# Eight-core decoder layer: attention's instruction orders dealt anew, and the stages behind attention rebuilt

## The diff under test

The four orders of attention are dealt anew. Behind attention: the layer norm centres its input while GpSimd takes the power, and scales afterwards; for the second norm there is no scaling pass, and the factor rstd goes into the silu, the expert weights, the router's exponent and limits, and a diagonal matrix through which the residual is added to the output's bank. In the mix, exp(k) is taken once and exp(k + u) is a second pair of ScalarE activations; both products with v are on GpSimd; the division is done per half. The router keeps its converted indices and pair sums in PSUM. Its logits are multiplied behind the first term of the first gate tile. Fewer warm-up matmuls are issued.

```diff
 PE_ORDER = words(
-    "kq0@0 kq1@1 bc0@7 kq2@3 bc1@4 kq3@5 bc2@6 ss0@2 gq0@0 v0@3 ss1@1 z0@7 gq1@2 kq4@4 bc3@1 kq5@3 bc4@5 ss2@0 v1@2 "
-    "kq6@6 ss3@1 kq7@0 bc5@5 gq2@7 z1@4 gq3@1 z2@0 ss4@3 gq4@7 bc6@1 z3@5 v2@3 bc7@4 ss5@6 gq5@1 z4@2 ss6@0 vt0@5 "
-    "ss7@2 z5@6 z6@0 gq6@6 v3@2 X32.0@5 X32.1@0 U32.0@7 v4@5 vt1@0 U32.1@4 X64.0@3 gq7@1 v5@7 XU64.0@6 v6@4 v7@0 "
-    "T64.0@3 U64.1@2 z7@1 X128.0@6 T64.1@3 vt2@5 XU128.0@2 vt3@6 W0@3 U128.1@2 W1@1 O0@5 W2@3 O1@2 W3@1 X32.2@6 "
-    "X32.3@3 O2@5 O3@1 U32.2@2 U32.3@6 y0@7 vt4@3 X64.2@5 vt5@2 y1@1 XU64.2@6 o0@7 T64.2@5 U64.3@4 X128.2@6 T64.3@3 "
-    "y2@5 vt6@4 XU128.2@2 o1 W4@6 U128.3@3 W5@1 O4@2 vt7@6 O5@0 W6@5 o2 W7@3 O6@1 y3@4 O7@2 y4@0 o3 y5@5 o4 y6@6 o5 "
-    "y7@3 o6 o7")
+    "kq0@0 kq1@1 kq2@2 kq3@3 bc0@4 kq4@5 bc1@6 ss0@7 v0@0 bc2@2 ss1@1 gq0@4 gq1@6 kq5@7 ss2@3 gq2@1 kq6@0 bc3@2 "
+    "bc4@5 ss3@3 bc5@4 kq7@6 gq3@2 bc6@5 v1@3 z0@6 z1@7 ss4@1 bc7@2 v2@4 z2@0 v3@5 z3@1 vt0@3 v4@6 gq4@2 z4@7 ss5@0 "
+    "z5@1 ss6@7 z6@4 ss7@1 X32.0@4 X32.1@0 gq5@7 gq6@1 U32.0@4 gq7@2 U32.1@0 X64.0@7 v5@4 v6@0 XU64.0@7 v7@1 "
+    "T64.0@2 U64.1@3 X128.0@7 T64.1@5 vt1@2 XU128.0@3 vt2@7 vt3@6 W0@5 U128.1@3 W1@2 O0@5 W2@7 O1@3 z7@2 W3@5 "
+    "X32.2@6 X32.3@7 U32.2@3 O2@5 O3@6 y0@4 vt4@5 U32.3@7 vt5@3 y1@6 X64.2@4 o0@7 XU64.2@6 o1 T64.2@4 U64.3@2 y2@0 "
+    "X128.2@6 T64.3@4 o2 XU128.2@2 y3@0 vt6@4 W4@6 W5@5 O4@3 U128.3@2 vt7@6 O5@1 W6@4 W7@5 O6@3 O7@2 y4@6 o3 y5@1 "
+    "o4 y6@4 o5 y7@0 o6 o7")
 ACT_ORDER = words(
-    "tapk0 gexp0 tapk1 stbl0 tapk2 siluk0 sq0 tapk3 siluk1 sq1 siluk2 tapv0 siluk3 tapk4 sq2 tapk5 ext0 sq3 z0 "
-    "tapk6 siluk4 tapk7 siluv0 sq4 siluk5 ext1 sq5 z1 siluk6 siluk7 tapv1 z2 z3 sq6 z4 sq7 z5 vt0 z6 X32.0 X32.1 "
-    "tapv2 siluv1 tapv3 tapv4 X64.0 ext2 put0 U64.0 X64.1 ext3 T64.0 siluv2 U64.1 siluv3 siluv4 X128.0 T64.1 tapv5 "
-    "U128.0 X128.1 z7 vt2 W0 U128.1 W1 vt3 W2 tapv6 W3 ms0 X32.2 ms1 X32.3 siluv5 ms2 y0 X64.2 put2 U64.2 X64.3 "
-    "siluv6 T64.2 U64.3 X128.2 T64.3 tapv7 U128.2 X128.3 W4 U128.3 siluv7 vt6 ms4 vt7 W7 y3 ms6 y5 y6 y7")
+    "tapk0 gexp0 tapk1 tapk2 stbl0 siluk0 sq0 tapk3 siluk1 sq1 tapk4 siluk2 tapv0 sq2 siluk3 tapk5 sq3 ext0 tapk6 "
+    "siluk4 sq4 tapk7 ext1 siluk5 tapv1 z0 z1 z2 siluv0 z3 sq5 siluk6 sq6 z4 siluk7 siluv1 tapv2 sq7 z5 z6 tapv3 "
+    "X32.0 tapv4 X32.1 ext2 put0 X64.0 put1 ext3 U64.0 X64.1 T64.0 U64.1 X128.0 T64.1 siluv2 siluv3 U128.0 X128.1 "
+    "vt1 W0 vt2 U128.1 W1 tapv5 siluv4 vt3 ms0 W2 W3 X32.2 ms1 tapv6 X32.3 siluv5 tapv7 y1 X64.2 put2 z7 U64.2 "
+    "X64.3 siluv6 T64.2 U64.3 T64.3 X128.2 U128.2 X128.3 W4 W5 siluv7 U128.3 vt7 W6 y3 W7 ms6 ms7 y5 y6")
 DVE_ORDER = words(
-    "mset0 ck0 beta0 ck1 scan0 norm0 scan1 norm1 ck3 bp0 bp1 scan2 scan3 norm2 scan4 ck4 norm3 ck5 bp2 bp3 scan5 "
-    "norm4 ck6 scan6 inv0.0 inv1.0 inv2.0 inv3.0 inv4.0 inv5.0 inv6.0 norm5 inv7.0 norm6 inv8.0 norm7 inv9.0 bp4 "
-    "scan7 bp5 U32.0 bp6 U32.1 vt1 cv3 bp7 cv4 put1 inv0.1 inv1.1 inv2.1 inv3.1 inv4.1 inv5.1 inv6.1 inv7.1 inv8.1 "
-    "inv9.1 O0 O1 cv5 O2 U32.2 O3 U32.3 cv6 vt4 put3 vt5 ms3 y1 cv7 y2 W5 O4 O5 W6 sx3 ms5 O6 O7 y4 ms7 sx7")
+    "ck0 mset0 ck1 scan0 beta0 scan1 norm0 ck3 norm1 scan2 ck4 norm2 bp0 bp1 scan3 scan4 norm3 ck5 bp2 bp3 scan5 "
+    "ck6 scan6 norm4 scan7 inv0.0 inv1.0 inv2.0 inv3.0 inv4.0 inv5.0 inv6.0 inv7.0 inv8.0 inv9.0 norm5 norm6 norm7 "
+    "bp4 bp5 U32.0 U32.1 bp6 bp7 vt0 cv3 cv4 inv0.1 inv1.1 inv2.1 inv3.1 inv4.1 inv5.1 inv6.1 inv7.1 inv8.1 O0 "
+    "inv9.1 O1 cv5 O2 U32.2 O3 y0 U32.3 ms2 cv6 put3 ms3 y2 sx3 vt4 vt5 cv7 vt6 O4 ms4 O5 ms5 sx4 O6 sx5 y4 O7 sx6 "
+    "sx7 y7")
 POOL_ORDER = words(
-    "ck2 diag0 diag1 cv0 diag2 ext0 diag3 ck7 ext1 kn0 diag4 diag5 cv1 diag6 hold0 diag7 cv2 ext2 ext3 hold1 qs0 "
-    "sc0 sx0 sc1 sx1 sc2 kn1 sx2 sc3 sc4 sx4 sc5 sx5 sc6 sx6 sc7")
+    "ck2 diag0 diag1 cv0 diag2 ext0 diag3 ck7 ext1 cv1 hold0 diag4 diag5 kn0 diag6 diag7 cv2 ext2 ext3 qs0 sc0 sx0 "
+    "kn1 sc1 sx1 hold1 sc2 sx2 sc3 sc4 sc5 sc6 sc7")
...
-def layer_norm(v, dve, acc, x, stats, mv, rstd, ln, done, meanwhile=None):
+
+
+def layer_norm(v, dve, acc, x, stats, mv, rstd, ln, done, centered):
 
     v.bn_stats(stats[:], x).then_inc(ln, 1)
     dve.wait_ge(ln, done + 1)
     v.bn_aggr(mv[:], stats[:]).then_inc(ln, 1)
     dve.wait_ge(ln, done + 2)
     v.tensor_scalar(rstd[:], mv[:, 1:2], LN_EPS, None, ALU.add).then_inc(ln, 1)
-    if meanwhile:
-        meanwhile()
-    dve.wait_ge(ln, done + 4)
-    v.tensor_scalar(acc[:], x, mv[:, 0:1], rstd[:], ALU.subtract, ALU.mult).then_inc(ln, 1)
+    v.tensor_scalar(acc[:], x, mv[:, 0:1], None, ALU.subtract).then_inc(centered, 1)
...
+def layer_norm_scale(v, dve, acc, rstd, ln, done, centered, n):
+    dve.wait_ge(centered, n)
+    dve.wait_ge(ln, done + 4)
+    v.tensor_scalar(acc[:], acc[:], rstd[:], None, ALU.mult).then_inc(ln, 1)
...
-WARM_START, WARM_MIX, WARM_NORM, WARM_TOKENS = 5, 12, 5, 1
+WARM_START, WARM_MIX, WARM_NORM = 5, 10, 3
...
+    idxf, pair_sums = tbank[:, D:D + 8], tbank[:, D + 8:D + 8 + NC]
...
-        pe.wait_ge(y_step, 1)
         for k in range(KT):
+            pe.wait_ge(y_step, k + 1)
             last = mm(dbank[:, k * P:k * P + P], num[:, k, :], ident, start=False, stop=(k == KT - 1))
         last.then_inc(y_tr, 1)
...
-        pe.wait_ge(ln, LN2)
+        pe.wait_ge(centered, 2)
         for bank in (hibank, tbank):
             for k in range(KT):
                 last = tr(bank[:, k * S:k * S + S], acc[:, k * P:k * P + P], ident)
             last.then_inc(x_tr, 1)
-        mm(dbank[:, 0:D], ident, acc[:], start=True, stop=False)
-        keep_clock(WARM_TOKENS, ubank[0])
-        pe.wait_ge(x_ev, 1)
-        pe.wait_ge(mix.loaded, 16 * mix.nload)
-        for k in range(KT):
-            last = mm(hbank[1][:, 0:NE], xT[:, k, :], gate[:, k, :], start=(k == 0), stop=(k == KT - 1))
-        last.then_inc(logit_done, 1)
         pe.wait_ge(x_hi, 1)
+
+        def logits():
+            pe.wait_ge(x_ev, 1)
+            pe.wait_ge(mix.loaded, 16 * mix.nload)
+            for k in range(KT):
+                last = mm(hbank[1][:, 0:NE], xT[:, k, :], gate[:, k, :], start=(k == 0), stop=(k == KT - 1))
+            last.then_inc(logit_done, 1)
...
+                if (kind, c) == ("gate", 0) and y == 1:
+                    logits()
...
+            if c == 0:
+                pe.wait_ge(scaling_set, 1)
+                mm(dbank[:, 0:D], scaling[:], acc[:], start=True, stop=False)
...
-        f(by_half(ubank[0]), by_half(kbank), ACT.Exp).then_inc(ek_done, 1)
         f(ek[:, :, 1:], by_half(kbank), ACT.Exp).then_inc(ek_done, 1)
+        for k in range(KT):
+            last = f(ekf[:, k], kbank[:, k * S:k * S + S], ACT.Exp, bias=mix.u[:, k:k + 1])
+        last.then_inc(ekf_done, 1)
...
-        act.wait_ge(route, ROUTE_EXP)
-        f(ex[:], ex[:], ACT.Exp).then_inc(ex_done, 1)
+        act.wait_ge(mx_done, 1)
+        act.wait_ge(ln, LN2)
+        f(ex[:], hbank[1][:, 0:NE], ACT.Exp, bias=mx[:], scale=rstd[:]).then_inc(ex_done, 1)
...
-            f(sg[:, c % 2, 0:n], gbank[c % 2][:, 0:n], ACT.Silu).then_inc(sg_done, 1)
+            f(sg[:, c % 2, 0:n], gbank[c % 2][:, 0:n], ACT.Silu, scale=rstd[:]).then_inc(sg_done, 1)
...
-        layer_norm(v, dve, acc, tbank[:, 0:D], stats, mv, rstd, ln, 0,
-                   meanwhile=lambda: split_lo(dve, v, "gate", 0, 0))
+        layer_norm(v, dve, acc, tbank[:, 0:D], stats, mv, rstd, ln, 0, centered)
+        split_lo(dve, v, "gate", 0, 0)
+        layer_norm_scale(v, dve, acc, rstd, ln, 0, centered, 1)
         split_lo(dve, v, "gate", 0, 1)
...
-        dve.wait_ge(ek_done, 2)
...
-        dve.wait_ge(mix.loaded, 16 * mix.nload)
-        v.tensor_tensor(ekv[:, :, 1:], by_half(ubank[0]), val[:], ALU.mult).then_inc(ekv_done, 1)
         v.tensor_tensor_scan(bbank[:, 0:KT * R], steps, flat(ek), 0.0, ALU.mult, ALU.add).then_inc(scan_done, 1)
+        dve.wait_ge(scan_done, 2)
+        dve.wait_ge(ekf_done, 1)
+        v.tensor_tensor(den[:], ekf[:], by_scan(bbank)[:, :, 0:S], ALU.add).then_inc(den_step, 1)
         dve.wait_ge(ekv_done, 1)
...
-        dve.wait_ge(scan_done, 2)
-        dve.wait_ge(mix.first_set, 1)
+        dve.wait_ge(scan_done, 3)
+        dve.wait_ge(ekvf_done, 1)
+        numbank = by_scan(abank)[:, :, 0:S]
+        v.tensor_tensor(numbank, ekvf[:], numbank, ALU.add).then_inc(num_step, 1)
+        dve.wait_ge(den_step, 1)
         for k in range(KT):
-            v.scalar_tensor_tensor(den[:, k], ek[:, k, 1:], first[:, k:k + 1], by_scan(bbank)[:, k, 0:S], ALU.mult, ALU.add
-                                   ).then_inc(den_step, 1)
-        dve.wait_ge(scan_done, 3)
-        for k in range(KT):
-            v.scalar_tensor_tensor(num[:, k], ekv[:, k, 1:], first[:, k:k + 1], by_scan(abank)[:, k, 0:S], ALU.mult, ALU.add
-                                   ).then_inc(num_step, 1)
-        dve.wait_ge(den_step, KT)
-        v.reciprocal(den[:], den[:]).then_inc(den_step, 1)
-        dve.wait_ge(den_step, KT + 1)
-        dve.wait_ge(num_step, 2)
```

(92 more changed lines are left out.)

## The program it belongs to

```python
# x, ctx: (8, 128, 256); each stage adds to the residual and is layer-normed after it
x = layernorm(x + gated_delta_attention(x))          # 16 key heads, 32 value heads of 128
# ... inside: projections, 4-tap causal conv + silu, l2norm of q and k, decays g, betas,
#     S_t = exp(g_t) S_(t-1) + k_t (v_t - S k_t) beta_t ; o_t = S_t q_t ; rmsnorm(o * silu(z)) @ w_out
# WKV mix: k = x, v = ctx, w = -exp(time_decay), u = time_first; running sums over time
#     y_t = (A + exp(u + k_t) v_t) / (B + exp(u + k_t)) ; A, B <- exp(w) A + exp(k_t) v_t, exp(w) B + exp(k_t)
x = layernorm(x + wkv(x, ctx))
# router: logits = x @ gate.T ; top 4 of sigmoid(logits) ; weights softmax(logits) at those, normalised
# 32 experts of 96 and 16 of 128:  sum_e  (silu(x Wg_e) * (x Wu_e) * cw_e) @ Wd_e
x = layernorm(x + experts(x))
```

## Baseline

| what | us |
|---|---|
| median of 3 runs (lowest, highest) | 202.17 (200.3, 202.34) |
| profiled execution, its own time | 203.39 |
| its span, slowest core (core 2), granted clock 0.983 | 201.3 |
| fastest core (core 0), granted clock 1.000 | 196.2 |
| core 4, granted clock 0.995 | 200.1 |
| PE busy in 0 to 62, 62 to 132.6, 132.6 to 147, 147 to 201.3 us | 59.1, 67.9, 13.6, 49.3 |

### Its profile

One profiled execution on the slowest core, in us unless ns is written; L12 is line 12 of the kernel. 1 busy time (PEld: TensorE's weight loads), 2 busy tenths in 40 slices (PEclk: granted clock), 3 DMA queues, 4 the chain that ended last, 5 costly groups with the idle time before them and its releaser, 6 DMA issues.

```text
span 201.3 us, 5111 instructions; the slowest of 8 cores (196.2 to 201.3 us)
## 1 busy us (share of the span) xinstructions
PE 189.9 (94%) x1950; PEld 166.3 (83%) x1950; DVE 146.5 (73%) x413; ACT 111.9 (56%) x261; POOL 86.8 (43%) x98
## 2 busy tenths in 40 slices
PE   7999999999976999999899999999999999999990
PEld 7899799668656997798778999878798999888880
DVE  0779899798999499898893675148679968982212
ACT  3087286456233497888767455466068668752220
POOL 5108999998597993003941058227520000000001
PEclk9999999999996699999999999999999999999999
DMA  6999996666464146400011212659999999600000
GB/s 161 281 311 326 345 309 206 220 191 170 151 185 134 53 146 186 146 0 7 5 22 63 80 29 67 196 153 278 319 301 348 344 339 339 268 5 0 0 0 26
DMA packets 10535, 33.75 MB, mean 168 GB/s; under 512 B 1168, under 2 KB 1808, under 8 KB 10512
## 3 DMA queue, kind: packets, MB, share of 16 engines
q1 hardware_dynamic: 10512, 33.44, 52.3%
HBM read 33.30 MB, written 0.13 MB: 166 GB/s over the span
## 4 chain that ended last, share of the span: by engine, by line
PE 37%; issue 33%; POOL 17%; DVE 7%; ACT 2%; DMA 2%; POOLq 0%
PE bank L438 7%; PE bank L580 7%; POOL tap_prod L989 5%; PE bank L553 4%; PE bank L561 4%; POOL wr L1230 3%; POOL kq L991 3%; PE bank L568 2%; PE bank L505 2%; DMA head<-in_head 2%; PE bank L515 2%; PE bank L474 2%; PE bank L519 2%; PE bank L502 1%; POOL vv L991 1%
## 5 line engine op out<-in xcount | busy, mean ns | idle before, releaser
L438 PE MATMUL bank<-head,slabs 128*128 128x128 f32 x256 | 34.9, 297 | 0.0
L438 PEld LDWEIGHTS bank<-head,slabs 128*128 128x128 f32 x256 | 33.6, 211 | 1.4 <-DMA slabs<-in_weights 0.6
L1292 PE MATMUL bank<-wr,xr 128*128 128x384 f32 (+1 forms) x144 | 31.4, 367 | 0.0
L1292 PEld LDWEIGHTS bank<-wr,xr 128*128 128x128 f32 x144 | 25.8, 188 | 2.2
L1127 POOL TENSOR_TENSOR rstd<-rstd,powers 128x1 f32<-128x1 f32 x3 | 2.3, 771 | 53.2 <-DVE rstd L1118 53.2
L1446 DVE SCALAR_TENSOR_TENSOR h<-bank,cw,sg 128x96 f32<-128x96 f32 (+1 forms) x48 | 12.4, 321 | 9.1 <-ACT sg L1347 7.5
L809 DVE SCALAR_TENSOR_TENSOR vv<-bank,const,vv 128x127 f32<-128x127 f32 (+2 forms) x60 | 15.8, 340 | 3.1 <-ACT vv L644 3.1
L447 PE MATMUL bank<-slabs,head 128*128 128x512 f32 x32 | 15.1, 601 | 0.0
L580 PE MATMUL bank<-slabs,Y 128*128 128x256 f32 x64 | 15.1, 381 | 0.0
L989 POOL TENSOR_TENSOR tap_prod<-raw,const 128x508 f32<-128x508 f32 (+2 forms) x12 | 13.2, 1103 | 0.6
L1230 DVE TENSOR_TENSOR wr<-more_slabs,wr 128x768 fp32r<-128x768 f32 (+1 forms) x12 | 12.1, 1042 | 1.9 <-ACT wr L1222 1.9
(11 more groups left out here) (192 smaller groups left out, 429.7 us busy)
## 6 DMA issues: line engine op xcount, KB each, us to landing
slabs<-in_weights SPq DMA_DIRECT2D x36, 512.0 KB, 6.1
slabs<-in_weights SPq DMA_DIRECT2D x12, 384.0 KB, 4.1
more_slabs<-in_weights SPq DMA_DIRECT2D x12, 384.0 KB, 9.8
more_slabs<-in_weights SPq DMA_DIRECT2D x8, 512.0 KB, 10.6
head<-in_head SPq DMA_DIRECT2D x1, 248.0 KB, 3.6
const<-in_table SPq DMA_DIRECT2D x1, 227.5 KB, 6.8
late<-in_late SPq DMA_DIRECT2D x1, 176.0 KB, 10.0
acc<-in_x SPq DMA_DIRECT2D x1, 128.0 KB, 9.7
```

What stands on the lines that cost most here:

```text
L438: last = mm(out[:, a * S:a * S + S], w[:, k, a * P:a * P + P], xT[:, k, :], start=(k == 0), stop=(k == KT - 1))
L1292: last = mm(bank[c % 2][:, 0:n], xr[x][:, k, :], w[y][:, k, :], start=(k == 0 and x == y), stop=(k == KT - 1 and x == 1))
```

## Measured

Faster: a run takes 1.1% less time than it did.

The changed kernel takes 199.82 us (median of 13 runs), the kernel before 202.28 us in the same rounds. The ratio of the two is 0.9889, with a 95% interval of 0.9849 to 0.993. The runs of either kernel in which one die ran at a lower clock throughout (216 to 223 us) are left out of the ratio.

A forecast was written before the change was run, and what follows sets the result against it. The prediction took TensorE to bound the kernel nearly everywhere except two places. It summed 1.8 + 1.0 + 2.3 = 5.1 us, less about 0.4 for collisions, to reach 197.5 us, in a range of 194.5 to 200.5.

The forecast's parts named there:

- The inverse starts 1 us earlier, as the ScalarE table load moves behind the first copy of a projection out of PSUM: Before attention's 16-wide inverse: a table load of 1.28 us goes behind the copy, so GpSimd's convolutions start about 1 us earlier.
- Three normalisations leave the inverse, so it gets shorter: Attention's 16-wide inverse: three normalisations of about 0.4 us each leave its middle; with the earlier load it ends some 2 us sooner.
- TensorE's wait of 1.85 us in front of the 32-wide products goes (1.8 us): Attention, behind the 16-wide inverse: the inverse ends sooner, so TensorE's wait of 1.85 us goes, counted as 1.8 us.
- The clock no longer falls behind that wait (1.0 us): Attention, after the wait: the clock loss, about 2 us on the slowest core, goes in most runs; half is counted.
- The 3.78 us that the forecast read from the kernel before: Attention, after TensorE's wait: eight projections were said to take 3.78 us at clock 0.82, where 1.95 is usual.
- The rest of attention stays the same: Attention beyond the inverse, the wait and the clock: it is TensorE's own work and stays the same.
- Behind attention, 2.3 us come through to the end: Chain behind attention, 132.6 to 146.1 us: experts start 2.5 us sooner, TensorE is then full, all 2.3 us reach the end.
- The claim that the router finishes 2.2 us sooner: Router behind attention: it finishes about 2.2 us sooner, so that the first down tiles don't wait.
- 0.4 us for collisions of GpSimd's products with the splits: Deduction from the summed gain: about 0.4 us lost as GpSimd's products collide with the splits.
- the 2.8 us forecast in attention, for the wait and the clock: Attention: 1.8 us for TensorE's wait before the 32-wide products and 1.0 us for the clock behind it.

## Afterwards

### Why the direction was right and the size twice too large

The forecast was 197.5 us, 4.7 us below the kernel before; the change brought 2.46 us (202.28 to 199.82). The main cause of the measured gain being so small is the same in both places that the change touches: some of VectorE's instructions, above all those with two SBUF inputs, stand still while GpSimd works through a pass of its own, and the change puts more of GpSimd's passes beside VectorE's critical steps. It is shown by two runs. With one small buffer of the router moved to PSUM, so that the expert weights' instruction has one SBUF tensor less to read, that instruction fell from 1.58 to 0.25 us and the stretch from the first to the last layer norm from 63.32 to 61.99 us. With one GpSimd convolution beside attention's 16-wide inverse cut short (a part of the computation left out), the inverse fell from 14.68 to 10.29 us and the way to attention's end by 2.2 us.

Step by step, with LN1, LN2 and LN3 for the start of the three layer norms behind attention, and medians of the 8 cores:

- **The inverse starts 1 us earlier, as the ScalarE table load moves behind the first copy of a projection out of PSUM:** wrong. GpSimd's first convolution, which waits for that copy, starts at 14.26 us, 14.48 before, and the inverse starts 31.5 us behind it in both. I had read the load from the chain of the slowest core. On core 0 of the kernel before, the load (11.47 to 12.75 us) ended before the projection in front of the copy did (12.91 us), and the convolution began at 13.63 us already. After the change that projection waits for its slab of weights until 11.1 us on core 4. So the load cost something on core 2, where it stands at 13.41 us in the chain of waits, and nothing on core 0.
- **Three normalisations leave the inverse, so it gets shorter:** they left it, and it got 0.54 us longer (14.14 to 14.68). They had cost some 0.3 us each, 0.9 together. But VectorE's pieces of the inverse were held by GpSimd in both kernels, and longer after: by 4.4 us, as the run with the shortened convolution shows (14.68 less 10.29), against some 3 us before, an estimate (14.14 less 10.29 and less the 0.9). The convolution of the values, which the new order starts as soon as the inverse starts, holds five products at 0.85 to 1.10 us that take 0.18 to 0.26 us without it. In the old order one of the three normalisations had kept GpSimd idle for 2.78 us, and four of the five products ran free in this gap. This step failed for want of a look at what GpSimd would do beside the inverse.
- **TensorE's wait of 1.85 us in front of the 32-wide products goes (1.8 us):** it stayed, 1.68 to 1.93 us on all cores, as the inverse it waits for got no shorter.
- **The clock no longer falls behind that wait (1.0 us):** it falls more often, on six cores of eight (one before), to 0.83 or 0.68 in the stretch of 60 to 70 us. From the inverse's end to attention's end the two cores without a dip took 66.97 us each, those at 0.83 took 67.4 to 68.0, and that at 0.68 took 69.17: the dips cost 0.4 to 2.2 us. With the new orders alone the clock fell on six cores, with the old orders under the rebuilt stages on three, with the whole change and the router's buffer in PSUM on all eight, and with the inverse's wait taken away under the new orders on one. The length of the wait doesn't decide it by itself: the two cores of the changed kernel that kept 1.00 had the longest ones, 1.92 and 1.93 us. What does stays open. The Trainium skill, "TensorE: Matmul & The Clock Gate", section "What's actually happening", names 1.2 and 2.4 GHz as the two levels; the records of the eight products of 128x256 behind the wait, at 2.56 to 3.78 us on the six cores with a dip against 1.99 us on the two without, agree with a part of them at the lower level. (The 3.78 us that the forecast read from the kernel before were sixteen products of 128x128, not eight.)
- **The rest of attention stays the same:** it gained 1.2 us (68.79 to 67.56), dips included; in the run with the router's buffer in PSUM, with the same orders, it took 68.21. The new TensorE order has projections between the small dependent products. TensorE's idle time in this stretch fell from 1.6 to 3.0 us, by core, to 0.3 to 0.9; on core 1, for one, the gaps of 1.00 and 0.28 us at L499 and L519 of the old order have no counterpart.
- **Behind attention, 2.3 us come through to the end:** 0.9 us did. The pieces in front were even better than forecast: LN1 to LN2 lost 1.2 us and the experts started 3.1 us earlier (forecast 2.5). But 2.2 us of it was given back in the first expert tile. For 1.3 us TensorE waited for the first h (the first expert tile's activations times their weights), because the router's last step was held until GpSimd's splits ended, the passes that make the low parts of the expert weights. Before the change two of them ran behind LN2 and ended ahead of this step; the change moved a third behind them. The rest, 0.9 us, is the router's product and the residual's product that now stand behind the start of the experts instead of before it, and so it never was a gain. The claim that the router finishes 2.2 us sooner was the failed step: counted from LN2, the first h comes at 7.74 us, 7.59 before, so with LN1 to LN2 it comes only 1.05 us sooner. With the router's buffer in PSUM LN1 to LN3 is 2.2 us shorter than before the change, about what was forecast for this part.
- **0.4 us for collisions of GpSimd's products with the splits:** the collision was looked for on the wrong engine; it was of GpSimd's splits with VectorE's router, at 1.3 us.

By marks, the change is worth 0.9 us behind attention and 0.7 us in it (1.2 less 0.54). How the remaining 0.9 us of the 2.46 comes about stays open. The slowest core depends on when the first weights come (13.2 to 18.4 us until GpSimd's first convolution over all cores and kernels here) and on its dips of the clock. Open too are TensorE's gaps that have no releaser.

That the direction came out right was in part luck. Of the 2.8 us forecast in attention, for the wait and the clock, none came; the 0.7 us that did come is from the order of TensorE's pieces, which the forecast had put at nothing.

### What to carry to other kernels

Before you move work to GpSimd, or let it start sooner, list VectorE's instructions beside it that read two SBUF tensors: each of them, however small, can cost the rest of GpSimd's pass, and here one input in PSUM freed it. An engine's wait can be worth keeping when it leaves a shared resource to the critical engine. And an earlier start of a stage is no gain by itself: count where its second input comes from, and what work only moved behind the mark.

### What the runs showed of the hardware that was not expected

- A VectorE product of 32 columns took 0.19 us alone and 0.88 us beside GpSimd's convolution; one of the router took 1.58 us beside three passes of 5.51 us together. Moving the output alone to PSUM did little (0.66 to 0.58 us), moving an input did nearly all (1.58 to 0.25 us).
- Instructions with one input were held too: a copy of 2 columns within SBUF took 0.89 us at the start of the inverse and 0.17 us with that convolution cut short, and two scalings of 256 columns took 2.59 us in the kernel before and 0.80 us in that run. The reductions kept their time. And not every pass of GpSimd holds: beside its power of 8 columns (1.67 us, kernel before, core 0) the same copy and the first product of the inverse took 0.17 us each.
- The clock of one core can fall while that of its neighbours stays: in the kernel before, core 2 alone had 0.66 in 60 to 70 us, behind gaps of 1.85 and 0.81 us; core 4, with gaps of 1.52 and 1.31 us in the same stretch, kept 1.00.
- The cores differ by up to 4.9 us in the start of their first GpSimd pass on the convolution in one execution (13.54 to 18.43 us, old orders with the rebuilt stages), and the slowest core of that execution, at 201.9 us, is the one that started last.
